# Engine orders and PSUM banks laid out anew in a three-attention block on eight cores

### Which function is being tuned?

```python
def block(x, ctx, keep):                       # per core: x, ctx are 256 x 256, 16 heads of 16
    # l0: softmax attention of x over ctx, with biases; the row maximum is subtracted
    x = layer_norm(softmax(Q(x) @ K(ctx).T / 4) @ V(ctx) @ Wo + bo + x, eps=1e-6)
    # sa: self attention; e = exp(scores), probabilities e / sum(e), masked by query
    x = layer_norm(x + attention(x, x, keep))
    # ca: attention of x over ctx, the same way, without a mask
    x = layer_norm(x + attention(x, ctx))
    # ff: 256 -> 1024 -> 256
    return layer_norm(x + gelu(x @ w1 + b1) @ w2 + b2)
```

### What was edited?

No operation is added or left out, and none changes its size. The order of calls is rewritten on TensorE, ScalarE, VectorE and GpSimd; the tables of banks and of signal orders, and the waits, follow from it. In sa the projection of v and q for tile 0 goes before that of k, both projections of k before the first scores, and the second half of ca's k projection goes behind `turn_norm(sa, 0)`. In sa and ca, VectorE does the turning, dividing and turning back for both halves of tile 0 side by side. GpSimd's `last_beta` goes ahead of sa's layer norms. The core of the diff:

```diff
 
 BANKS = {
-    "l0": {"q": (0, 7), "k": (6, 7), "v": (6, 7), "turn": (6, 3),
-           "max": {(0, 0): (0, 4), (0, 1): (0, 2), (1, 0): (0, 2), (1, 1): (4, 2)},
-           "scores": {(0, 0): (0, 6), (0, 1): (6, 4), (1, 0): (2, 4), (1, 1): (2, 6)}, "acc": ((0, 1), (1, 0)),
-           "out": (4, 5), "xnT": ((3, 2), (1, 7))},
-    "sa": {"q": (0, 1), "k": (4, 0), "v": (6, 0),
-           "scores": {(0, 0): (4, 2), (0, 1): (4, 6), (1, 0): (2, 6), (1, 1): (4, 2)}, "acc": ((1, 0), (2, 1)),
-           "out": (0, 5), "xnT": ((0, 4), (4, 5))},
-    "ca": {"q": (4, 0), "k": (4, 2), "v": (1, 0),
-           "scores": {(0, 0): (0, 2), (0, 1): (2, 6), (1, 0): (0, 6), (1, 1): (2, 6)}, "acc": ((4, 1), (5, 0)),
-           "out": (4, 1), "xnT": ((2, 3), (2, 3))},
-    "ff": {"up": {(t, f): bank for t, banks in enumerate(((4, 6, 0, 7, 7, 3, 4, 0), (4, 0, 2, 3, 7, 3, 0, 0)))
+    "l0": {"q": (2, 2), "k": (3, 2), "v": (2, 3), "turn": (2, 5),
+           "max": {(0, 0): (4, 0), (0, 1): (4, 6), (1, 0): (6, 4), (1, 1): (0, 4)},
+           "scores": {(0, 0): (2, 6), (0, 1): (2, 0), (1, 0): (2, 4), (1, 1): (0, 4)}, "acc": ((7, 6), (1, 0)),
+           "out": (6, 7), "xnT": ((5, 2), (7, 0))},
+    "sa": {"q": (2, 4), "k": (1, 2), "v": (6, 5),
+           "scores": {(0, 0): (0, 4), (0, 1): (2, 6), (1, 0): (0, 2), (1, 1): (2, 6)}, "acc": ((6, 5), (7, 1)),
+           "out": (4, 5), "xnT": ((4, 1), (4, 5))},
+    "ca": {"q": (7, 7), "k": (4, 6), "v": (0, 3),
+           "scores": {(0, 0): (6, 0), (0, 1): (0, 2), (1, 0): (4, 0), (1, 1): (0, 6)}, "acc": ((5, 4), (7, 4)),
...
@@ -422,62 +421,63 @@
             pe.wait_ge(loaded["sa_in"], 16)
             pe.wait_ge(*l0.xT_out_1.at(0))
             pe.wait_ge(*l0.xT_out_0.at(0))
-            project_tile(sa, "k", 0)
-            pe.wait_ge(*ca.v_out.at(1))
+            project_v(sa, 0)
             project_tile(sa, "q", 0)
-            project_v(sa, 0)
             pe.wait_ge(*l0.xn_done.at(1))
             turn_norm(l0, 1)
+            project_tile(sa, "k", 0)
+            pe.wait_ge(*l0.xT_out_1.at(1))
+            pe.wait_ge(*l0.xT_out_0.at(1))
+            project_tile(sa, "k", 1)
             pe.wait_ge(*sa.k_out.at(0))
-            pe.wait_ge(*sa.q_out.at(0))
             scores(sa, 0, 0)
-            pe.wait_ge(*l0.xT_out_0.at(1))
-            pe.wait_ge(*l0.xT_out_1.at(1))
-            project_tile(sa, "k", 1)
+            pe.wait_ge(*sa.v_out.at(0))
+            scores(sa, 0, 1)
+            pe.wait_ge(*sa.exp_done.at(0, 0, 1))
             project_tile(sa, "q", 1)
-            pe.wait_ge(*sa.k_out.at(1))
-            scores(sa, 0, 1)
             project_v(sa, 1)
             pe.wait_ge(*sa.q_out.at(1))
+            pe.wait_ge(*sa.exp_done.at(0, 0, 0))
+            scores(sa, 1, 0)
+            pe.wait_ge(*sa.clip_done.at(0, 0, 0))
             pe.wait_ge(*sa.exp_done.at(0, 1, 1))
-            scores(sa, 1, 0)
+            attend(sa, 0, 0, 0, first=True)
+            pe.wait_ge(*sa.clip_done.at(0, 1, 0))
             pe.wait_ge(*sa.v_out.at(1))
+            attend(sa, 0, 1, 0)
             attend(sa, 0, 0, 1, first=True)
             pe.wait_ge(*sa.clip_done.at(0, 1, 1))
             attend(sa, 0, 1, 1)
-            attend(sa, 0, 0, 0, first=True)
-            pe.wait_ge(*sa.clip_done.at(0, 1, 0))
-            attend(sa, 0, 1, 0)
+            pe.wait_ge(*sa.exp_done.at(1, 0, 1))
+            pe.wait_ge(*sa.acc_turned.at(0, 0))
+            scores(sa, 1, 1)
             pe.wait_ge(*sa.exp_done.at(1, 0, 0))
-            scores(sa, 1, 1)
-            pe.wait_ge(*sa.acc_turned.at(0, 0))
             project_v(ca, 0)
             pe.wait_ge(loaded["wo_sa"], 16)
-            pe.wait_ge(*sa.out_seeded.at(0))
+            pe.wait_ge(*sa.ctxT_out.at(0, 0))
+            project_out(sa, 0, 0, first=True)
             pe.wait_ge(*sa.ctxT_out.at(0, 1))
-            project_out(sa, 0, 1, first=True)
-            pe.wait_ge(*sa.ctxT_out.at(0, 0))
-            project_out(sa, 0, 0)
-            pe.wait_ge(*sa.exp_done.at(1, 1, 0))
-            project_half(ca, "k", 0)
+            project_out(sa, 0, 1)
             pe.wait_ge(*sa.exp_done.at(1, 1, 1))
+            pe.wait_ge(*sa.clip_done.at(1, 0, 0))
             attend(sa, 1, 0, 0, first=True)
+            pe.wait_ge(*sa.clip_done.at(1, 1, 1))
+            attend(sa, 1, 1, 1, first=True)
+            attend(sa, 1, 0, 1)
             pe.wait_ge(*sa.clip_done.at(1, 1, 0))
             attend(sa, 1, 1, 0)
-            pe.wait_ge(*ca.v_out.at(0))
-            attend(sa, 1, 0, 1, first=True)
-            pe.wait_ge(*sa.clip_done.at(1, 1, 1))
-            attend(sa, 1, 1, 1)
             pe.wait_ge(*sa.xn_done.at(0))
             turn_norm(sa, 0)
+            project_half(ca, "k", 1)
             pe.wait_ge(loaded["wq_ca"], 16)
+            pe.wait_ge(*sa.xT_out_1.at(0))
             pe.wait_ge(*sa.xT_out_0.at(0))
-            pe.wait_ge(*sa.xT_out_1.at(0))
             project_tile(ca, "q", 0)
+            pe.wait_ge(*sa.ctxT_out.at(1, 1))
+            project_out(sa, 1, 1, first=True)
             pe.wait_ge(*sa.ctxT_out.at(1, 0))
-            project_out(sa, 1, 0, first=True)
-            pe.wait_ge(*sa.ctxT_out.at(1, 1))
-            project_out(sa, 1, 1)
+            project_out(sa, 1, 0)
+            pe.wait_ge(*ca.k_out.at(1))
             pe.wait_ge(*ca.q_out.at(0))
             scores(ca, 0, 0)
...
@@ -487,31 +487,33 @@
             pe.wait_ge(*sa.xT_out_0.at(1))
             pe.wait_ge(*sa.xT_out_1.at(1))
             project_tile(ca, "q", 1)
+            pe.wait_ge(*ca.clip_done.at(0, 0, 1))
             attend(ca, 0, 0, 1, first=True)
             pe.wait_ge(*ca.clip_done.at(0, 0, 0))
             attend(ca, 0, 0, 0, first=True)
+            pe.wait_ge(*ca.exp_done.at(0, 1, 0))
+            pe.wait_ge(*ca.q_out.at(1))
+            scores(ca, 1, 1)
             pe.wait_ge(*ca.clip_done.at(0, 1, 0))
             attend(ca, 0, 1, 0)
-            pe.wait_ge(*ca.exp_done.at(0, 1, 1))
-            pe.wait_ge(*ca.q_out.at(1))
-            scores(ca, 1, 1)
             pe.wait_ge(*ca.clip_done.at(0, 1, 1))
             attend(ca, 0, 1, 1)
+            pe.wait_ge(*ca.exp_done.at(1, 1, 0))
+            pe.wait_ge(*ca.acc_turned.at(0, 1))
+            scores(ca, 1, 0)
             pe.wait_ge(loaded["wo_ca"], 16)
-            pe.wait_ge(*ca.out_seeded.at(0))
-            pe.wait_ge(*ca.ctxT_out.at(0, 0))
-            project_out(ca, 0, 0, first=True)
-            pe.wait_ge(*ca.acc_turned.at(0, 1))
+            pe.wait_ge(*ca.ctxT_out.at(0, 1))
+            project_out(ca, 0, 1, first=True)
+            project_out(ca, 0, 0)
             pe.wait_ge(*ca.exp_done.at(1, 1, 1))
-            scores(ca, 1, 0)
-            pe.wait_ge(*ca.ctxT_out.at(0, 1))
-            project_out(ca, 0, 1)
             pe.wait_ge(*ca.clip_done.at(1, 1, 0))
             attend(ca, 1, 1, 0, first=True)
             pe.wait_ge(*ca.exp_done.at(1, 0, 0))
+            pe.wait_ge(*ca.clip_done.at(1, 1, 1))
             attend(ca, 1, 1, 1, first=True)
             pe.wait_ge(*ca.clip_done.at(1, 0, 0))
...
+            evac_v(ca, 1)
+            evac_v(sa, 0)
+            act.wait_ge(*sa.scores_full[1].at(0, 0))
             exp(sa, 0, 0, 1)
+            act.wait_ge(*sa.scores_full[0].at(0, 1))
+            exp(sa, 0, 1, 0)
+            exp(sa, 0, 0, 0)
             act.wait_ge(*sa.scores_full[1].at(0, 1))
             exp(sa, 0, 1, 1)
+            act.wait_ge(*l0.xo_done.at(0))
+            act.wait_ge(*sa.q_out.at(1))
+            seed_out(sa, 0)
             act.wait_ge(*sa.v_full.at(1))
             evac_v(sa, 1)
-            exp(sa, 0, 1, 0)
-            act.wait_ge(*sa.scores_full[0].at(1, 0))
-            exp(sa, 1, 0, 0)
             act.wait_ge(*sa.scores_full[1].at(1, 0))
             exp(sa, 1, 0, 1)
-            act.wait_ge(*l0.xo_done.at(0))
-            act.wait_ge(*sa.acc_turned.at(0, 1))
-            seed_out(sa, 0)
-            act.wait_ge(*sa.scores_full[0].at(1, 1))
-            exp(sa, 1, 1, 0)
+            exp(sa, 1, 0, 0)
             act.wait_ge(*sa.scores_full[1].at(1, 1))
             exp(sa, 1, 1, 1)
+            exp(sa, 1, 1, 0)
             act.wait_ge(*l0.xo_done.at(1))
...
+            dve.wait_ge(*sa.acc_turned.at(0, 0))
+            denominators(sa, 0, 0)
+            dve.wait_ge(*sa.acc_turned.at(0, 1))
+            denominators(sa, 0, 1)
+            dve.wait_ge(keep_ready, 1)
+            dve.wait_ge(*sa.den_done.at(0, 0))
+            keep_queries(0, 0)
+            dve.wait_ge(*sa.den_done.at(0, 1))
+            keep_queries(0, 1)
+            dve.wait_ge(*sa.den_kept.at(0, 0))
+            normalise(sa, 0, 0)
+            dve.wait_ge(*sa.den_kept.at(0, 1))
+            normalise(sa, 0, 1)
+            dve.wait_ge(*sa.norm_done.at(0, 0))
+            turn_back(sa, 0, 0)
+            dve.wait_ge(*sa.norm_done.at(0, 1))
+            turn_back(sa, 0, 1)
             dve.wait_ge(*sa.exp_done.at(1, 0, 0))
             clip(sa, 1, 0, 0)
```

(192 more changed lines are left out.)

138 lines of the change are left out of this document (59 added, 79 removed).

### What did one profiled run look like?

How to read it: one execution, slowest core, us unless ns; L and a number is a source line. 1 busy time by engine, 2 the same in 40 slices (tenths; PEclk the granted TensorE clock), 3 DMA queues, 4 the chain that set the end, 5 groups by cost and what they waited for, 6 DMA issues and landing times.

```text
span 86.9 us, 2116 instructions; the slowest of 8 cores (86.1 to 86.9 us)
## 1 busy us (share of the span) xinstructions
PE 75.8 (87%) x901; PEld 56.7 (65%) x901; DVE 50.0 (58%) x123; ACT 42.5 (49%) x74; POOL 20.7 (24%) x35
## 2 busy tenths in 40 slices
PE   3968968998999999999999969599997999999910
PEld 1335636674886869796778846467654999899800
DVE  1030589998008594607699697699997822170070
ACT  6002033217798822386969220892989351743400
POOL 6900000500000203910000400994026326020020
PEclk9999999999999999999999999999999999999998
DMA  0989999889998000000000000000000000001001
GB/s 1 306 162 331 343 352 270 182 174 290 354 370 317 8 0 4 0 8 0 0 8 0 0 0 8 0 0 0 4 8 0 0 0 0 0 8 60 0 0 60
DMA packets 2457, 7.88 MB, mean 91 GB/s; under 512 B 272, under 2 KB 528, under 8 KB 2064
## 3 DMA queue, kind: packets, MB, share of 16 engines
q1 hardware_dynamic: 2448, 7.75, 29.6%
HBM read 7.48 MB, written 0.26 MB: 89 GB/s over the span
## 4 chain that ended last, share of the span: by engine, by line
PE 57%; DVE 16%; issue 9%; DMA 7%; ACT 3%; POOL 2%; SPq 1%; POOLq 1%; DVEq 0%
PE ps L248 55%; DMA qk<-in_qk 7%; DVE rneg L778 7%; DVE probs L796 3%; ACT probs L583 2%; PE ps L251 2%; POOL rstd L1099 2%; DVE xn L825 1%; DVE acc L799 1%; DVE stats L819 1%; SPq L239 1%; POOLq L162 1%; DVE out_rows L838 1%; ACT l_kT L589 1%; ACT sa_normT L607 1%
## 5 line engine op out<-in xcount | busy, mean ns | idle before, releaser
L583 ACT ACTIVATE probs<-ps 128x1024 f32<-128x1024 f32 x24 | 23.6, 1026 | 8.7 <-PE ps L248 8.7
L1099 POOL TENSOR_TENSOR rstd<-mv,neg_half 128x1 f32<-128x1 f32 x8 | 5.1, 635 | 49.2 <-DVE mv L822 49.2
L796 DVE TENSOR_SCALAR probs<-probs 128x1024 f32<-128x1024 f32 x16 | 11.4, 728 | 4.1 <-ACT probs L583 4.1
L778 DVE TENSOR_REDUCE rneg<-ps 128x4 f32<-128x1024 f32 x8 | 9.4, 1219 | 1.0 <-PE ps L248 1.0
L248 PEld LDWEIGHTS ps<-ca_normT,w 128*128 128x128 f32 x64 | 8.4, 191 | 0.7 <-issue 0.2
L799 DVE STREAM_TRANSPOSE acc<-ps 128x256 f32<-128x256 f32 x12 | 5.2, 437 | 6.1 <-PE ps L248 6.0
L248 PE MATMUL ps<-ca_normT,w 128*128 128x128 f32 x64 | 8.7, 277 | 0.0
L819 DVE BATCH_NORM_STATS2 stats<-ps 128x6 f32<-128x256 f32 x8 | 3.5, 433 | 8.7 <-PE ps L248 8.7
L248 PE MATMUL ps<-w,hidden 128*128 128x256 f32 x32 | 8.4, 380 | 0.0
L612 ACT ACTIVATE hidden<-ps,wo_pack 128x128 f32<-128x128 f32 x16 | 5.5, 369 | 5.3 <-PE ps L248 5.2
L248 PEld LDWEIGHTS ps<-w,hidden 128*128 128x128 f32 x32 | 5.4, 191 | 0.4
(11 more groups left out here) (96 smaller groups left out, 126.8 us busy)
## 6 DMA issues: line engine op xcount, KB each, us to landing
w<-in_L_xattn_w SPq DMA_DIRECT2D x2, 1024.0 KB, 19.1
rows<-in_rows SPq DMA_DIRECT2D x1, 1152.0 KB, 15.6
sa_in<-in_sa_in SPq DMA_DIRECT2D x1, 768.0 KB, 9.1
ca_kv<-in_ca_kv SPq DMA_DIRECT2D x1, 512.0 KB, 10.2
xq_pack<-in_xq SPq DMA_DIRECT2D x1, 386.0 KB, 3.7
ck<-in_ck SPq DMA_DIRECT2D x1, 384.0 KB, 5.6
wo_pack<-in_wo_l SPq DMA_DIRECT2D x1, 266.5 KB, 7.1
qk<-in_qk SPq DMA_DIRECT2D x1, 256.0 KB, 6.4
```

Of the source, the lines that this page charges most:

```text
L583: nc.scalar.activation(probs[2 * t + kt][:, 2 * p:2 * p + 2, :], ps[:, at:at + 2, :], ACT.Exp, scale=SCALE).then_inc(*ph.exp_done.next(t, ...
L778: nc.vector.tensor_reduce(rneg[:, t, half, 2 * p:2 * p + 2, :], ps[:, at:at + 2, :].rearrange("p j (e n) -> p j e n", e=EO), AX.X, ALU.max ...
L796: nc.vector.tensor_scalar(at, at, CLIP_LO, CLIP_HI, ALU.max, ALU.min).then_inc(*ph.clip_done.next(t, kt, p))
L1099: nc.gpsimd.tensor_tensor(rstd[:, t:t + 1], mv[:, t, 1:2], neg_half[:, t:t + 1], ALU.pow).then_inc(*rstd_done.next(t))
```

### What were the times without the change?

| | |
|---|---|
| time, median of 3 (lowest to highest) | 88.48 us (88.47 to 88.64) |
| the profiled execution's own time | 88.68 us |
| its span on the slowest core (all cores) | 86.9 us (86.1 to 86.9) |
| PE busy | 75.8 us, 87% |
| VectorE, ScalarE, GpSimd busy | 50.0, 42.5, 20.7 us |
| share of PE in the chain that ended last | 57% |
| granted TensorE clock, mean of that core | 0.996 |

### What happened to the run time?

Change in run time: +0.92%.

The new kernel takes 89.40 us (median of 4 runs, 89.09 to 89.52) against 88.52 us (88.47 to 88.64) for the old one beside it: ratio 1.0092, 95% interval 1.0064 to 1.012. It is 0.9 us slower. Times are medians over all executions of a kernel; ratios and their intervals leave out the slow ones, which took over 1.5% longer than the kernel's fastest or had one die longer than the other at a lower clock.

A forecast was written before the change was run, and what follows sets the result against it. TensorE was taken to bound the kernel nearly everywhere, leaving only its idle time to win. Costs of 1.8 us less gains of 1.1 gave 0.7, taken as 0.4 for partly hidden waits: 88.9 us, range 87.8 to 89.8.

The forecast's parts named there:

- the feed-forward part has nothing to give back: Feed-forward part: it has almost no idle time to give back; no gain or cost was counted there.
- two waits of 0.4 us in sa: sa, tile 0: side-by-side dividing and turning back has less TensorE work to hide it, 0.4 us; the attend behind waits 0.4 more.
- the k half covers 0.6 us: sa: half of ca's k projection behind the first layer norm's transpose covers the 0.6 us wait for transposed columns.
- later first projections of sa: Start of sa: its first projections no longer cover the second tile's layer norm of l0, a cost of 0.25 us.
- The wait for the second tile in sa: sa: the 0.9 us wait stays, as only one block of scores stands between second output projection and its transpose.
- The wait of the last scores for the second turn: ca: the last scores now wait for the second turn of tile 0, a cost of 0.45 us.
- The 0.3 us counted as a gain from less contention: ca: moving GpSimd's bias sum ahead shortens a clip that ran beside GpSimd's additions, a gain of 0.3 us.
- The 0.2 us for columns written before the clips: ca: columns are written before the clips, a gain of 0.2 us.
- the 0.3 us for an output projection that starts with the late half: ca: the output projection starts with the half that is ready last, a cost of 0.3 us.

The follow-up runs named there:

- the first edit: The new kernel with ScalarE's copies of the value bias moved back behind the eviction of l0's second k half: 89.12 us, ratio 1.0025 to the old kernel.

### Why the prediction had the side right and the places wrong

The prediction was 88.9 us (87.8 to 89.8) for a kernel that took 89.40 against 88.52: slower, by 0.9 us and not by the 0.4 that was forecast. It summed waits in self attention (sa) and in the attention over the context (ca), and most of the loss arose elsewhere. Up to the end of ca the new kernel, counted from the eviction of l0's second k half, was only 0.11 us behind the old one. That the side came out right is therefore in good part luck.

**The main cause is a bias copy that stands ahead of an eviction and waits for a load.** ScalarE now copies l0's value bias into PSUM before it evicts the second half of k. On core 6 the load of the bias landed at about 11.7 us; the half of k was full at 11.02 us, and its eviction began at 11.98 us. The same core, with an equally late load, evicted at 10.60 us in the old kernel and was the fastest of the eight (86.1 us). Now it is the slowest (87.7 us, the next 87.1). Since the time is that of the slowest core, this makes 0.6 us of the 0.9 in the traced execution. The other 0.28 us come from the order behind the eviction: from there to the last six matmuls all eight cores took 70.25 to 70.27 us, before 69.96 to 69.98. The late eviction also shows in another trace of the unchanged new kernel, where a core got the load at 12.2 us and evicted at 12.52, the others by 11.46. With the copies behind the eviction alone, a core with a 9.4 us load evicted at 11.36, and the kernel took 1.0025 times the old one's time (0.9997 to 1.0052). With the load issued earlier and the copies left in place it took 1.0021 (0.999 to 1.0053), beside 1.0054 (1.0016 to 1.0093) for the unchanged new kernel on that chip. In an execution with the copies ahead of the eviction but with no such load over 7.8 us (tile 0 of ca was in the old order there), the slowest span was 87.1 us. The timings agree with the traces and do not prove the size by themselves, as their intervals overlap. How much this part costs hangs on how late the latest load is: about 0.6 us in the first chip's trace and 0.3% on the third chip, where it is no larger than what the order behind the eviction costs. The Trainium skill, "PSUM — Partial Sum Buffer", section "Engine vs sequencer instructions", calls ScalarE's queue a strict FIFO; the trace agrees, with a ready eviction held for 0.96 us behind a copy that waited for its load.

**Step that failed: nothing of the front was in the sum.** The prediction began its costs at sa. The moved copy stood in the full diff, and the page before gave 6.4 us from issue to landing for the bias. That was the value of one core, the one with the fastest load; core 6 had 9.1 us in the same execution. With the page's figure alone the copy looks free.

**Step that failed: the feed-forward part has nothing to give back.** It could still lose. A copy of the residual stood ahead of two GELUs and waited 0.59 us for GpSimd's sum; a later projection needed the bank of one of them. With that copy behind the GELUs, on top of the first edit, the distance from the k eviction to the last matmuls fell from 70.26 us to between 70.10 and 70.12 on every core, and the ratio to 0.9997 (0.9959 to 1.0035); the unchanged new kernel stood at 1.0054 on that chip. The part from the first up projections to the last six matmuls took 13.96 us in the old kernel, 14.13 in the new one and 13.99 with this edit.

**Step that failed: two waits of 0.4 us in sa.** The prediction took it that both halves of tile 0 are now divided and turned back side by side in sa, with less TensorE work to hide it. The old kernel already did this: its trace has the divisions and the turns back as pairs (0.49 and 0.50 us), and so has the new one. From the second turn to the clips behind the turns back VectorE took 1.74 us before and 1.73 after. Only in ca is this order new. Neither wait came. The output projection after the divided contexts started at 47.27 us with no idle time listed before it, and the attends behind it took 2.04 us for 1.95 before, so at most 0.1 us of waiting.

**Step that failed: the k half covers 0.6 us.** Moved behind sa's first transpose it did cover the wait of 0.64 us for the columns there. But it had kept TensorE busy ahead of that transpose, and now TensorE waits 0.48 us there for the normalised tile. From the output projection of tile 0 in sa to ca's first query projection the new kernel takes 4.62 us (47.27 to 51.89) for 4.98 (46.42 to 51.40), with the same work between: 0.36 us won and not 0.6.

**Steps that held.** The later first projections of sa cost 0.21 us of waiting for l0's second layer norm, forecast at 0.25. The wait for the second tile in sa stayed (0.89 us before, 0.81 after). Counted from the k eviction, sa ended 0.06 us earlier than before.

**ca: one wait held in kind, three terms did not.** The wait of the last scores for the second turn was forecast at 0.45 us and measured at 0.67. It was not worth its own length. ca as a whole lost 0.25 us, and with tile 0 in the old order the distance fell only by 0.05, because three clips then ran beside GpSimd again (2.96 us), and the queries of tile 1 were written 0.8 us later (47.53 us behind the k eviction, 46.71 in the new kernel). The 0.3 us counted as a gain from less contention are real on VectorE: three clips beside GpSimd took 2.90 us before (1.04, 0.89 and 0.97), and the first three take 2.46 now (1.82, and half of 1.28). TensorE got none of it that the traces show, as it then waited for the turn. The 0.2 us for columns written before the clips were not won either: ca's second query projection waited 0.17 us for its columns before and 0.19 after. And the 0.3 us for an output projection that starts with the late half did not come: it started at 63.49 us with no idle time listed before it. The Trainium skill, "SBUF — State Buffer", section "Who interferes with whom", says that a VectorE operation in a two-port mode and a GpSimd operation exclude each other for a whole instruction. The trace agrees that they disturb each other, clips of 0.65 us becoming up to 1.04 and GpSimd's sums of 0.72 us becoming 1.19. Whether one waits for the whole of the other cannot be read from them. Of 0.28 us that the order behind the eviction costs, 0.15 are shown to be the GELUs' and 0.05 the order of tile 0 in ca. Where the other 0.08 lie is open.

### What carries over to other kernels?

Where the time is that of the slowest core, read what a reordered instruction waits for on every core, not on the profiled one: a load with slack on seven cores can be late on the eighth. On an engine that runs its list in order, work that is on the path goes ahead of a copy that waits for a load or for GpSimd. And a removed wait is worth at most what the next one leaves: measure the distance between two fixed points on all cores. Here it agreed within 0.04 us on at least seven of the eight cores in every trace, while whole times of one kernel spread over 0.4 us and more.

### What was not expected of the hardware?

The same load takes very different times on the eight cores of one execution: `first_rows` 6.4 to 9.1 us from issue to landing in the old trace, 6.8 to 9.1 in the new one, 6.7 to 9.6 in its repetition. Core 6 was the late one in both traces of the first chip, core 1 (9.4 us) or core 7 (8.8 us) in two kernels on the second, core 3 (9.6 us) on the third. In one kernel on the second chip no core was late (7.3 to 7.8 us).

Behind the loads the eight cores run almost as one: 69.96 to 69.98 us for four fifths of the span. The exceptions are single cores: 70.35 us among cores of 69.95 to 69.98, 70.38 among 70.25 to 70.27, 70.51 among 70.24 to 70.28, and 71.33 among 70.24 to 70.27.

The last of these is the core with the 9.6 us load. TensorE had idled 2.33 us for the late eviction, then began again at 13.13 us, and from 15 to 18 us its granted clock was 0.50 (1.2 GHz): sixteen matmuls took 2.09 us for 1.15. On core 6 of the first chip it had idled 1.57 us, and the clock stayed at 1.00. On a core of the second chip that idled 3.43 us for another late load, the clock was 0.50 from 9 to 15 us. So in two of these three traces a late load was followed by a lower clock, and cost more than its own delay. Whether the idle time brings the lower clock was not tested.
